# A graph network on one core: unit maps built inside the sort, foreign flags kept as bytes, loads split and reordered

## The chip, the cores and the metric

The kernel runs on one core of a Trainium2 chip. The metric is device time in microseconds (us) for one launch. Engines are called PE (TensorE), DVE (VectorE), ACT (ScalarE), POOL (GpSimd) and SP (SyncE, which here only issues DMA transfers). ACT and POOL issue transfers too.

## What is computed

A message-passing network over 6250 nodes with 48 features and 200,000 edges with 40 features each, cut to what matters:

```python
gate = silu(edge_attr @ F1W + F1b) @ F2W + F2b + (emb[z[src]] * (emb[z[dst]] @ adapt)).sum(-1)
msg = gate * h[dst] * (cw * mult[dst])[:, None]
h = ln(h + segment_sum(msg, src) / segment_sum(mult[dst], src))
for i in range(4):
    Q, K = ln(h @ Wq[i]), ln(h @ Wk[i])
    score = (Q[src] * K[dst]).sum(-1) + 0.1 * (edge_attr * Q[src][:, :40]).sum(-1) + logm[dst]
    es = exp(score - segment_max(score, src)[src])
    aggi = segment_sum(es / segment_sum(es, src)[src] * (h[dst] @ Wm[i]), src)
    h = ln(h + leaky(concat(h, aggi) @ Wu[i]))
```

A last graph convolution (a degree-normalised sum over `dst`, with weights `W1`) follows. All outputs are float32.

## The kernel before

Nodes lie in 50 blocks of 125. Edges are sorted on the chip so that a group of 128 x 4 edges touches one block of source nodes; there are 456 groups (`NG`), also taken in 228 pairs (`PAIRS`). The program is a row of stages, each written out per engine, with counting semaphores between the engines. Loops are unrolled over slots of buffers: `U` = 8 slots for groups, `R` = 6 for pairs.

- **Setup.** SP and ACT fill the record table `rec_d` with padding (4 transfers each, `fill_records`; 456 x 512 x 91 x 4 bytes, 85.0 MB in all). DVE and PE count edges per pair of blocks (49 chunks, DVE makes the masks of L654). From the counts come the tables `tab_g`, and from these, in 51 turns over `TW` (L720 to L728), the maps `moved`, which say where each unit of four edges lies. PE turns them over into `unit_of`.
- **Sort**, 391 steps (`STEPS`). Per step DVE makes block masks (`hots`), ranks and positions, and PE the running counts. DVE writes the target rows `idx`, and POOL scatters 4 x 128 records into `rec_d` (L1065).
- **Foreign stage** and then the **gate stage**, 456 groups each. In the gate stage DVE makes the one-hot `oh` of the own node, and from it `far_off` (L1352): 0 where the flag is set, -1e30 elsewhere, in bf16. ACT stores `oh` in the first half of a row of `yoh_d` and its transpose in `yohT_d`. SP stores `far_off` in the second half. Per group i SP loads the records, then stores `far_off` and `acc` of group i-4. Before it loads into a slot it waits on `slot_io` for all three stores of group i-8.
- **Four layers.** Each has a dense part, a stage of 456 groups that builds `xrow_d`, and the **pair stage** with 228 steps. In step i of the pair stage DVE makes products and scores of pair i, and ACT makes `masked` = `far_off` + score (8 ACTIVATEs, L1971). DVE takes maxima of pair i-1, PE spreads the maxima of pair i-2 over its edges (`gather_max`) and sums pair i-3, and ACT takes the exponentials of pair i-2. PE's `queries(i+1)` needs the load of `ohT2` and `own`. SP issues the loads of pair i once `l_agg` says that the sums of pair i-6 are made, in the order `ohT2`, two of `own`, `pair_oh`, all on one semaphore `y_in`.
- A message stage and a last summing stage, 456 groups each.

Of the kernel before, what the change touches and what calls it, by code (L numbers as in the profile page):

```python
# [7 lines left out]
BF16 = mybir.dt.bfloat16  # L8
ALU = mybir.AluOpType
# [44 lines left out]
TW = NB + 1  # L54
assert NG % U == 0 and PAIRS % R == 0 and NB * NP == N and NC_ * CH == NB and LONG % J == 0
# [52 lines left out]
def run_pairs(eng, body):  # L108

    rounds = (PAIRS - 1) // R  # L110
    for i in range(R):
        body(Pair(0, i), i)
    with eng.Fori(1, rounds) as t:
# [38 lines left out]
def build(nc, x, src, dst, ea, weight, z, mult, Wq, gq, bq, Wk, gk, bk, Wm, Wu, go, bo,  # L152
          F1W, F1b, F2W, F2b, gn, bn, emb, adapt, W1, b1, out):
    ctx = ExitStack()
    with ctx:
# [9 lines left out]
        def dram(name, shape, dt=F32):  # L165
# [15 lines left out]
        yoh_d = dram("yoh_d", [NG, P, 2 * EG], BF16)  # L181
# [106 lines left out]
        pair_oh = ([oh_t[:, s * G * 2 * EG:(s + 1) * G * 2 * EG] for s in range(2)]  # L288
                   + [wide_t[:, s * G * 2 * EG:(s + 1) * G * 2 * EG] for s in range(R - 2)])
        ohT2 = ([ohT_t[:, s * G * EG:(s + 1) * G * EG] for s in range(U // G)]  # L290
                + [more_t[:, (2 + s) * G * EG:(3 + s) * G * EG] for s in range(R - U // G)])
        pair_hots = [t.rearrange("p (g k j n) -> p k g j n", g=G, k=2, j=J) for t in pair_oh]
        far_off = [wide_t[:, s * EG:(s + 1) * EG] for s in range(U)]
# [34 lines left out]
        place_of = work[0:TG, 0:EG].rearrange("p (q n) -> p q n", q=J)  # L328
        moved = [work[0:TG, (1 + k) * EG:(2 + k) * EG].rearrange("p (q n) -> p q n", q=J) for k in range(2)]
        jump = rec_t[0:TG, 0:2 * EG].rearrange("p (k q n) -> p k q n", k=2, q=J)  # L330
# [3 lines left out]
        tab_g = [flat_o[0:TG, k * EG:k * EG + J * 2 * TW] for k in range(2)]  # L334
# [108 lines left out]
        with nc.Block() as block:  # L443
            @block.sync
            def _(sp):
# [20 lines left out]

                sp.wait_ge(fills, 1)
# [9 lines left out]
                sp.wait_ge(setup_s, 2)  # L477
                sp.dma_start(emb2_d, emb_sb[:, :]).then_inc(emb_out, 16)
# [17 lines left out]
            def _(pool):  # L496
# [3 lines left out]
                for k in range(2):  # L500
# [8 lines left out]
                pool.iota(place_of, pattern=[[TG * P, J], [1, P]], base=0, channel_multiplier=P,  # L509
                          allow_small_or_imprecise_dtypes=True).then_inc(consts, 1)  # L510
                pool.wait_ge(consts, 9)
# [16 lines left out]
            def _(pe):  # L528
                pe.wait_ge(consts, 11)
# [43 lines left out]
                pe.wait_ge(base_v, 6)  # L573
                for k in range(2):
                    for q in range(J):
                        mm = pe.transpose(p_mT[k][:, q * TG:(q + 1) * TG], moved[k][:, q, :], ident[0:TG, 0:TG])
                mm.then_inc(setup_p, 1)

            @block.scalar
            def _(act):  # L580
                act.wait_ge(fills, 1)
                fill_records(act, NG // 2, NG)
# [3 lines left out]
                act.activation(emb_sb[:, EMB:2 * EMB], p_x[0:NELEM, 256:256 + EMB], ACT.Copy).then_inc(setup_s, 1)  # L586

# [12 lines left out]
            def _(v):  # L600
# [18 lines left out]
                for s in range(R):  # L619
                    v.memset(arg[s][:, :], 0.0)  # L620
                v.memset(acc_t[:, :], 0.0)
                v.memset(blk_row[:, 0:1], -1.0)
                v.wait_ge(consts, 11)
# [81 lines left out]
                for k in range(2):  # L705
# [7 lines left out]
                    v.tensor_copy(moved[k], place_of)  # L713
                    v.drain()
                v.drain().then_inc(base_v, 1)
                v.wait_ge(setup_p, 10)
                for k in range(2):
                    v.tensor_copy(tab_g[k], p_t[k][0:TG, 0:J * 2 * TW])
                v.drain()
                for t in range(TW):  # L720
                    for k in range(2):
                        for q in range(J):
                            at = q * 2 * TW + t
                            v.tensor_scalar(jump[:, k, q, :], place_of[:, q, :], tab_g[k][:, at:at + 1],
                                            tab_g[k][:, at + TW:at + TW + 1], ALU.is_ge, ALU.mult)
                    v.drain()
# [568 lines left out]
        with nc.Block() as block:  # L1295
            @block.sync
            def _(sp):
# [24 lines left out]
                for i in range(NG - 4, NG):  # L1322
                    store(i, i % U)
# [1057 lines left out]
```

## Time and profile before

| | us |
|---|---|
| median of 3 runs | 15358.32 (15350.19 to 15367.17) |
| profiled execution, its own time | 15406.5 |
| its span | 15404.6 |

A row of a stretch has its start and end, its length, the busy us (and instructions) of PE, PE's weight loads, DVE, ACT and POOL, the granted TensorE clock as a share of full speed, the share of time that the 16 DMA engines were busy, and GB/s. A row of a timeline has its start, its us, engine, line, operation and, in brackets, how long the engine sat idle before it. A wait is named with what ended it. "SPq" and "ACTq" are the queues by which SP and ACT issue transfers.

### The profile page before, as it was taken

The numbers are of one execution on the slowest core, as the hardware profiler recorded it, in microseconds if no ns is written. First come the engines' busy times: TensorE is split into PE (matmuls) and PEld (weight loads), VectorE is DVE, ScalarE is ACT, GpSimd is POOL, SyncE is SP. The second block draws the span as 40 slices with busy tenths as digits, with TensorE's granted clock in tenths as the row PEclk, the third lists the DMA queues.
The fourth block names the chain that finished last, engine by engine and source line by source line (L and its number), as shares of the span: only waits on it lengthen the run. The fifth ranks groups of instructions, "written<-read, shape, count | busy, mean of one in ns | idle before, by whom it ended". The sixth has DMA issues, their size and how long they took to land. (4 is left out here: it accounts for less than half of the span.)

```text
span 15404.6 us, 517229 instructions
## 1 busy us (share of the span) xinstructions
PE 9337.5 (61%) x128847; PEld 7756.7 (50%) x128847; DVE 9759.7 (63%) x34746; ACT 6233.6 (40%) x20389; POOL 8357.2 (54%) x11661
## 2 busy tenths in 40 slices
PE   2288887665666646666556566466665566664543
PEld 1155554555666645555545555455555455553333
DVE  5766666666666662488742788525886438884566
ACT  0133333333333322466622666324665226663321
POOL 2377777443222217666547566276664466663775
PEclk7555555555555557655567555575555665555555
DMA  7244444998666649988779888599886898884976
GB/s 238 56 118 118 118 118 111 300 298 228 190 190 190 190 115 365 312 238 233 211 218 371 234 239 232 133 371 297 238 239 184 261 355 235 235 235 122 255 163 111
DMA packets 3504824, 3336.37 MB, mean 217 GB/s; under 512 B 1395956, under 2 KB 3019872, under 8 KB 3504340
## 3 DMA queue, kind: packets, MB, share of 16 engines
q1 hardware_dynamic: 2452813, 1800.50, 41.0%
q0 software_dynamic: 344288, 824.24, 20.2%
q10 hardware_dynamic: 707488, 708.92, 13.4%
q8 instruction: 98, 1.61, 0.0%
q14 instruction: 137, 1.11, 0.0%
HBM read 2288.89 MB, written 1043.04 MB: 216 GB/s over the span
## 5 line engine op out<-in xcount | busy, mean ns | idle before, releaser
L1699 POOL DMA_INDIRECT own<-far_d,idx x1824 | 1724.3, 945 | 1482.9 <-issue 1064.7
L1065 POOL DMA_INDIRECT rec_d<-rec,idx x1564 | 1554.4, 994 | 708.4 <-issue 476.7
L1971 ACT ACTIVATE meta<-big_a,score 128x128 f32<-128x128 bf16 x4864 | 1543.8, 388 | 229.1 <-DVE score L1803 227.8
L1733 POOL DMA_INDIRECT tab<-xrow_d,idx x1216 | 1173.5, 965 | 506.9 <-issue 402.8
L2065 PE MATMUL p_mT<-ident,meta 128*128 128x128 f32 x1824 | 623.6, 445 | 1106.7 <-DVE meta L1813 1106.7
L1337 POOL DMA_INDIRECT tab<-xrow_d,idx x456 | 432.0, 947 | 1478.6 <-DVE idx L1392 1425.4
L1479 PE MATMUL p_agg<-work,meta 128*128 128x49 f32 x3648 | 872.4, 414 | 588.0 <-DVE acc L1381 437.5
L1095 PE MATMUL p_t<-own,hots 125*128 125x98 bf16 x10944 | 843.3, 248 | 559.5 <-DMA own<-far_d,idx 217.8
L1479 PEld LDWEIGHTS p_agg<-work,meta 128*128 128x128 f32 x3648 | 812.0, 328 | 623.9 <-issue 623.9
L1095 PEld LDWEIGHTS p_t<-own,hots 125*128 125x128 bf16 x10944 | 723.3, 121 | 667.0 <-issue 659.9
L1083 DVE TENSOR_SCALAR hots<-row_iota,rec 128x128 bf16<-128x128 bf16 x3648 | 683.3, 262 | 510.2 <-DMA own<-ei_d 484.6
L1983 ACT ACTIVATE rec<-work 128x392 bf16<-128x392 f32 x912 | 483.2, 530 | 1072.6 <-DVE work L1832 1072.6
L1720 POOL TENSOR_TENSOR arg<-drop,peaks 125x2 f32<-125x2 f32 x912 | 426.4, 468 | 873.1 <-ACT parts L1960 873.1
L1780 DVE SCALAR_TENSOR_TENSOR tab<-rec,p_t 128x160 f32<-128x160 f32 x912 | 293.8, 322 | 944.6 <-PE p_t L1095 813.7
L1095 PE MATMUL p_agg<-own,hots 125*128 125x98 bf16 (+1 forms) x8208 | 647.7, 252 | 384.2 <-DMA own<-far_d 158.4
L2065 PEld LDWEIGHTS p_mT<-ident,meta 128*128 128x128 f32 x1824 | 263.5, 204 | 1225.0 <-issue 1208.8
L1095 PE MATMUL p_mg<-own,hots 125*128 125x98 bf16 (+1 forms) x8208 | 645.1, 251 | 366.9 <-DMA own<-far_d 157.4
L1971 ACT ACTIVATE meta<-hots,score 128x128 f32<-128x128 bf16 x2432 | 771.2, 388 | 168.8 <-DVE score L1803 168.3
L1095 PEld LDWEIGHTS p_agg<-own,hots 125*128 125x128 bf16 x8208 | 545.6, 125 | 483.2 <-issue 478.6
L1843 DVE TENSOR_TENSOR rec<-work,rec 128x392 bf16<-128x392 f32 x912 | 517.2, 567 | 422.0 <-ACT rec L1988 416.0
L1095 PEld LDWEIGHTS p_mg<-own,hots 125*128 125x128 bf16 x8208 | 544.3, 125 | 463.3 <-issue 459.5
L854 DVE SCALAR_TENSOR_TENSOR hots<-row_out,tab,below 128x128 bf16<-128x128 f32 (+3 forms) x1564 | 767.1, 545 | 0.0
(366 smaller groups left out, 27885.1 us busy)
## 6 DMA issues: line engine op xcount, KB each, us to landing
xrow_d<-tab ACTq DMA_DIRECT2D x1824, 196.0 KB
big_a<-yoh_d SPq DMA_DIRECT2D x608, 512.0 KB
hots<-xohT_d SPq DMA_DIRECT2D x1824, 128.0 KB
hots<-yohT_d SPq DMA_DIRECT2D x608, 256.0 KB
hots<-yoh_d SPq DMA_DIRECT2D x304, 512.0 KB
rec<-xea_d SPq DMA_DIRECT2D x1824, 80.0 KB
row_out<-keyT_d SPq DMA_DIRECT2D x391, 256.0 KB
rec<-rec_d SPq DMA_DIRECT2D x456, 182.0 KB
```

The source lines that it names most:

```text
L854: ins = v.scalar_tensor_tensor(out=equal(s, j)[0:w, :, 0:w], in0=keyT[u % KR][0:w, 0:j + 1, 0:w], scalar=keys[0:w, ds(i * J + j, 1)], in1= ...
L1065: pool.indirect_dma_start(out=rec_d[:, :], out_offset=bass.IndirectOffsetOnAxis(ap=idx[u][0:w, j:j + 1], axis=0), in_=rec_w[u][0:w, j, :], ...
L1083: ins = v.tensor_scalar(place[:, j, :], row_iota[:, :], tile[:, j, col:col + 1], None, ALU.is_equal)
L1095: mm = pe.matmul(bank[:, j * width:(j + 1) * width], hotT[0:NP, j * P:(j + 1) * P], table[0:NP, k * width:(k + 1) * width], start=(k == 0) ...
L1337: pool.indirect_dma_start(out=row_f[u][:, 0:J * GW], out_offset=None, in_=xgate_d[:, :], in_offset=bass.IndirectOffsetOnAxis(ap=idx[u][:, ...
L1479: mm = pe.matmul(p_agg[:, 0:VW], ohf[u % S][:, j, :], gvals[u % 2][:, j, :], start=(j == 0), stop=(j == J - 1))
L1699: pool.indirect_dma_start(out=own[u][:, :], out_offset=None, in_=far_rows, in_offset=bass.IndirectOffsetOnAxis(ap=idx[u][:, 2:3], axis=0)) ...
L1733: pool.indirect_dma_start(out=pair_f[u][:, g * J * KW:(g + 1) * J * KW], out_offset=None, in_=xrow_d[:, :], in_offset=bass.IndirectOffsetO ...
L1843: v.tensor_tensor(v3[s][:, 2], frest[s], v3[s][:, 1], ALU.subtract).then_inc(l_v3, 1)
L1971: act.activation(masked[s][:, j, :], pair_hots[u][:, 1, j // J, j % J, :], ACT.Identity, bias=score[u][:, j:j + 1]).then_inc(l_mask, 1)
L1983: act.activation(v3[s][:, 0], fvals[s], ACT.Copy).then_inc(l_vhi, 1)
L2065: mm = pe.transpose(p_mT[s][:, g * P:(g + 1) * P], tops[s][:, g, :], ident[:, :])
```

## The change

Five edits stand together.

1. The 51 turns that build the maps leave setup. They become `jumps`, a quarter turn each, called after the body of 200 of the 391 sort steps; four more quarter turns and the last two steps of the map's making stand near the end of the sort. Their tiles move to unused columns of `row_out_t`.
2. In setup ACT's `fill_records` stands behind its two small copies (`embT`, `emb_sb`) and not ahead of them, and SP's store of `emb2_d` stands ahead of its fills.
3. `far_off` is written as bytes (1 where the flag is not set), and `yoh_d` shrinks from 1024 to 768 bf16 columns a row. The mask in ACT multiplies by -1e30 as it reads. In the gate stage SP stores `far_off` and `acc` of group i-7, not of i-4.
4. In the pair stage SP issues `ohT2` and `own` of pair i once `l_mg` says that the maxima of pair i-6 are spread, and `pair_oh` of pair i-1 behind them, on a semaphore of its own. Stores come two pairs later. PE's `queries` no longer waits for `pair_oh`.
5. In the pair stage ACT takes the two columns of exponentials that POOL prepared by a subtraction (L1720) straight from `peaks` and `drop`; POOL's subtraction is gone. ACT's order changes: `middle` comes ahead of `highs`, and the 8 masks are split 2 and 6 around `middles`, not 4 and 4.

```diff
 # setup, SP and ACT
+                sp.wait_ge(setup_s, 2)
+                sp.dma_start(emb2_d, emb_sb[:, :]).then_inc(emb_out, 16)
                 sp.wait_ge(fills, 1)
...
-                act.wait_ge(fills, 1)
-                fill_records(act, NG // 2, NG)
                 act.wait_ge(setup_p, 1)
                 act.activation(embT[:, :], p_x[0:EMB, 0:NELEM], ACT.Copy).then_inc(setup_s, 1)
                 act.wait_ge(setup_p, 2)
                 act.activation(emb_sb[:, EMB:2 * EMB], p_x[0:NELEM, 256:256 + EMB], ACT.Copy).then_inc(setup_s, 1)
+                act.wait_ge(fills, 1)
+                fill_records(act, NG // 2, NG)
 # sort, DVE
+                def jumps(t, k, half):
+                    for q in range(2):
+                        at = (2 * half + q) * 2 * TW
+                        v.tensor_scalar(jump[:, q, :], place_of[:, 2 * half + q, :], tab_g[k][:, ds(t + at, 1)],
+                                        tab_g[k][:, ds(t + (at + TW), 1)], ALU.is_ge, ALU.mult)
+                    v.drain()
+                    to = moved[k][:, 2 * half:2 * half + 2, :]
+                    v.tensor_tensor(to, to, jump, ALU.add)
+                    v.drain()
...
+                with v.Fori(0, turns) as r:
+                    for u in range(U):
+                        body(r * U + (U + u), u)
+                        jumps(r * 2 + u // 4, u // 2 % 2, u % 2)
 # gate stage, SP and DVE
-                    if at_least(i, 4):
-                        store(i - 4, (u - 4) % U)
+                    if at_least(i, U - 1):
+                        store(i - U + 1, (u + 1) % U)
...
-                    sp.dma_start(yoh_d[ds(i, 1), :, EG:2 * EG].rearrange("a p c -> p (a c)"), far_off[u]).then_inc(slot_io[u], 16)
+                    sp.dma_start(yoh_d[ds(i, 1), :, EG:HOTS].rearrange("a p c -> p (a c)"), far_off[u]).then_inc(slot_io[u], 16)
...
-                    v.tensor_scalar(far_off[u], oh_t[:, u * EG:(u + 1) * EG], BIG, -BIG, ALU.mult, ALU.add).then_inc(g_far, 1)
+                    v.tensor_scalar(far_off[u].bitcast(I8), oh_t[:, u * EG:(u + 1) * EG], -1.0, 1.0, ALU.mult, ALU.add).then_inc(g_far, 1)
 # pair stage, SP
-                            sp.wait_ge(l_agg, i + base - R + 1)
+                            sp.wait_ge(l_mg, i + base - R + 1)
...
+                    def load_hots(i, u):
+                        if at_least(i, R):
+                            sp.wait_ge(l_agg, i + base - R + 1)
+                            sp.sem_inc(held, 1)
                         sp.dma_start(pair_oh[u].rearrange("p (a n) -> p a n", a=G),
-                                     yoh_d[ds(i * G, G), :, :].rearrange("a p n -> p a n")).then_inc(y_in[u], 16)
+                                     yoh_d[ds(i * G, G), :, :].rearrange("a p n -> p a n")).then_inc(y_hot[u], 16)
...
                         load(i, u)
-                        if at_least(i, R):
-                            store(i - R, u)
+                        if at_least(i, 1):
+                            load_hots(i - 1, (u - 1) % R)
+                        if at_least(i, R + 2):
+                            store(i - R - 2, (u - 2) % R)
 # pair stage, POOL and ACT
-                        pool.tensor_tensor(arg[u][0:NP, GJ:GJ + G], drop[s][:, :], peaks[0:NP, ds(i * G + 1, G)], ALU.subtract)
...
-                            act.activation(masked[s][:, j, :], pair_hots[u][:, 1, j // J, j % J, :], ACT.Identity,
+                            act.activation(masked[s][:, j, :], far[u][j // J][:, j % J, :], ACT.Identity, scale=-BIG,
                                            bias=score[u][:, j:j + 1]).then_inc(l_mask, 1)
...
-                        act.activation(es[u][:, :], arg[u][:, :], ACT.Exp).then_inc(l_es, 1)
+                        for g in range(G):
+                            act.activation(es[u][0:NP, GJ + g:GJ + g + 1], peaks[0:NP, ds(i * G + (1 + g), 1)], ACT.Exp,
+                                           bias=drop[u % 2][:, g:g + 1], scale=-1.0)
+                        act.activation(es[u][:, 0:GJ], arg[u][:, 0:GJ], ACT.Exp).then_inc(l_es, 1)
```

Three places show what the edits make of the queues. The first is SP in the loop of the gate stage, here before, from one load to the wait ahead of the next. `rec` and `own` are the loads, `yoh_d<-big_a` is the store of `far_off`, and `slot_io4` counts the stores of slot 4.

```order
L1101 ISA [waits slot_io3,g_vals,l_neg]
L1307 DMA rec<-rec_d 128x364
L1308 DMA own<-ei_d 128x96
L1315 ISA [waits g_far]
L1315 DMA yoh_d<-big_a 128x512
L1318 ISA [waits g_acc]
L1318 DMA acc_d<-acc 128x49
L1101 ISA [waits slot_io4,g_vals,l_neg]
```

The same place now.

```order
L1126 ISA [waits slot_io5,g_vals,l_neg]
L1332 DMA rec<-rec_d 128x364
L1333 DMA own<-ei_d 128x96
L1340 ISA [waits g_far]
L1340 DMA yoh_d<-big_a 128x256
L1343 ISA [waits g_acc]
L1343 DMA acc_d<-acc 128x49
L1126 ISA [waits slot_io6,g_vals,l_neg]
```

In the body that loads slot 5 the store is now that of slot 6 (group i-7), and the next wait is on `slot_io6`: it waits for the store just issued. Before, the store was that of group i-4, and four bodies lay between it and the wait for its slot.

The second place is DVE in the sort, now, from the last instruction of one step (`idx`) to the masks of the next (`hots`); `row_out<-row_out` are the three instructions of `jumps`. Before, the `hots` rows came right behind `idx`.

```order
L867 TENSOR_TENSOR idx<-work 128x4 [waits sent0,s_rank,s_place]
L895 ISA
L895 REGISTER_ALU
L895 TENSOR_SCALAR row_out<-row_out 114x128
L895 ISA
L895 TENSOR_SCALAR row_out<-row_out 114x128
L899 TENSOR_TENSOR row_out<-row_out 114x256
L827 ISA [waits hist]
L827 TENSOR_TENSOR hots<-blk_iota,tab 128x200
```

Two compares and one addition now stand ahead of `hots`, which PE waits for.

The third place is SP in the loop of the pair stage, before.

```order
L1662 ISA [waits l_agg]
L1662 DMA hots<-yohT_d 128x2x512
L1666 DMA own<-own_d 128x147
L1666 DMA own<-own_d 128x147
L1667 DMA big_a<-yoh_d 128x2x1024
L1673 ISA [waits l_acc]
L1673 DMA acc_d<-acc 128x2x49
```

And now.

```order
L1689 ISA [waits l_mg]
L1689 DMA hots<-yohT_d 128x2x512
L1693 DMA own<-own_d 128x147
L1693 DMA own<-own_d 128x147
L1699 ISA [waits l_agg]
L1699 DMA hots<-yoh_d 128x2x768
L1705 ISA [waits l_acc]
L1705 DMA acc_d<-acc 128x2x49
```

The transfer of `yoh_d` is a quarter smaller, belongs to the pair before, and has a wait of its own; the first wait is for an earlier event.

## Rows read from the trace of the kernel before

**Rows 1.** Busy time by stretch: end of the fills, gate stage, first pair stage.

```profile
172.00:222.00 50.00, 25.80 (x523) 23.91 (x524) 43.02 (x25) 7.85 (x10) 0.00 (x0) 0.64 1.04 351
...
3679.00:5595.00 1916.00, 1243.51 (x10944) 1182.11 (x10944) 1302.18 (x5920) 659.12 (x1824) 432.01 (x456) 0.50 0.66 189
...
6389.00:7672.00 1283.00, 797.29 (x16758) 699.29 (x16759) 1028.55 (x2719) 858.37 (x2957) 802.93 (x1590) 0.50 0.82 233
```

**Rows 2.** Timeline of setup: start, us, engine, line, operation, idle before.

```profile
2.37 169.86 ACTq L384 DMA_DIRECT2D rec_d<-hots  x4
...
178.98 1.83 DVE L654 TENSOR_TENSOR big_a<-blk_iota,tab 128x1600 bf16<-128x1600 bf16 x1 [108.58 <-PE p_agg L549]
...
222.09 39.05 SPq L472 DMA_DIRECT2D msg_d<-fill_m  x1
...
342.31 0.27 SPq L487 DMA_DIRECT2D blk_d<-blk_g  x1
```

**Rows 3.** Timeline of setup, two of the 51 turns of the maps.

```profile
368.45 2.15 DVE L724 TENSOR_SCALAR rec<-work,own_out 114x128 f32<-114x128 f32 x8
...
372.11 2.28 DVE L724 TENSOR_SCALAR rec<-work,own_out 114x128 f32<-114x128 f32 x8
```

**Rows 4.** Timeline of the sort, one step, DVE and PE.

```profile
1503.18 0.64 DVE L846 TENSOR_TENSOR hots<-blk_iota,tab 128x200 bf16<-128x200 bf16 x2
...
1503.97 0.59 PE L1012 MATMUL p_mg<-identb,hots 128*50 128x128 bf16 x4 [0.88 <-DVE hots L846]
...
1507.39 0.37 DVE L871 TENSOR_TENSOR work<-p_mT,hots 128x200 f32<-128x200 f32 x1 [1.56 <-PE p_mT L1033]
...
1508.32 0.64 DVE L846 TENSOR_TENSOR hots<-blk_iota,tab 128x200 bf16<-128x200 bf16 x2
```

**Rows 5.** Groups of instructions: POOL's scatter in the sort; busy, mean ns, idle.

```profile
L1065 POOL DMA_INDIRECT rec_d<-rec,idx x1564 | 1554.4, 994 | 708.4 <-issue 476.7 <-DVE idx L886 231.4 <-DMA rec_d<-rec,idx 0.3
```

**Rows 6.** Timeline of the gate stage: one body of SP, and DVE.

```profile
4605.56 0.35 SPq L1307 DMA_DIRECT2D rec<-rec_d  x1
4606.10 0.35 SPq L1308 DMA_DIRECT2D own<-ei_d  x1
4606.72 0.36 SPq L1315 DMA_DIRECT2D yoh_d<-big_a  x1
4608.03 0.36 SPq L1318 DMA_DIRECT2D acc_d<-acc  x1
4609.03 0.74 DVE L1083 TENSOR_SCALAR hots<-row_iota,rec 128x128 bf16<-128x128 bf16 x4 [1.16 <-DMA own<-ei_d]
4609.69 0.35 SPq L1307 DMA_DIRECT2D rec<-rec_d  x1
```

**Rows 7.** Transfers by line: KB each, median us from issue to landing.

```profile
agg_in<-acc_d SPq DMA_DIRECT2D x150, 24.5 KB, 1.7
```

**Rows 8.** Timeline of the first pair stage: DVE's products of seven successive pairs.

```profile
7016.00 0.56 DVE L1797 TENSOR_TENSOR meta<-rec,p_own 128x392 f32<-128x392 f32 x1
7021.02 0.56 DVE L1797 TENSOR_TENSOR meta<-rec,p_x 128x392 f32<-128x392 f32 x1
7027.97 0.56 DVE L1797 TENSOR_TENSOR meta<-tab,p_own 128x392 f32<-128x392 f32 x1 [0.73 <-issue]
...
7049.57 0.56 DVE L1797 TENSOR_TENSOR meta<-rec,p_own 128x392 f32<-128x392 f32 x1
```

**Rows 9.** Timeline there: ACT's `highs`, a load of `yoh_d`, PE's `queries`.

```profile
7001.15 0.53 ACT L1983 ACTIVATE rec<-work 128x392 bf16<-128x392 f32 x1 [1.04 <-DVE work L1832]
...
7020.26 0.38 SPq L1667 DMA_DIRECT2D hots<-yoh_d  x1
...
7025.27 1.16 PE L2055 MATMUL p_own<-own,hots 125*128 125x49 bf16 x24 [1.31 <-DMA hots<-yoh_d]
```

**Rows 10.** What PE waited for ahead of `queries` (L2055): us, times.

```profile
  DMA big_a<-yoh_d: 251.9, 217
  DMA hots<-yoh_d: 233.4, 168
```

More of the change, by code:

```diff
@@ L105, in round, with run_pairs @@
         return self.turn + self.at // R
-def run_pairs(eng, body):
+def run_pairs(eng, body, first=1):
     rounds = (PAIRS - 1) // R
-    for i in range(R):
-        body(Pair(0, i), i)
-    with eng.Fori(1, rounds) as t:
+    for i in range(first * R):
+        body(Pair(0, i), i % R)
+    with eng.Fori(first, rounds) as t:
         for u in range(R):
@@ L908, in _ @@
                 v.tensor_tensor(c_parts[0][:, 2, :], c_left[0], c_parts[0][:, 1, :], ALU.subtract).then_inc(c_low, 1)
-                run_steps(v, body, STEPS)
+                def jumps(t, k, half):
[7 more added lines that the diff above has]
+                    v.drain()
+                turns = (TW - 1) // 2
+                main = (STEPS - 1) // U * U
+                for i in range(U):
+                    body(i, i)
+                v.wait_ge(consts, 13)
+                with v.Fori(0, turns) as r:
+                    for u in range(U):
+                        body(r * U + (U + u), u)
+                        jumps(r * 2 + u // 4, u // 2 % 2, u % 2)
+                with v.Fori(U + turns * U, main - U + 1, U) as i:
+                    for u in range(U):
+                        body(i + u, u)
+                for k in range(2):
+                    for half in range(2):
+                        jumps(TW - 1, k, half)
+                    v.tensor_scalar(moved[k], moved[k], float(PAD_UNIT if k else PAD_UNIT - 1), None, ALU.min)
+                v.drain().then_inc(base_v, 1)
+                for i in range(main, STEPS):
+                    body(i, i % U)
+                v.wait_ge(setup_p, 11)
+                for k in range(2):
+                    v.tensor_copy(unit_of[k][:, :], key_bank[2 * k][:, 0:NG])
+                v.drain()
             @block.scalar
@@ L1054, in _ @@
                 run_steps(pe, body, STEPS)
+                pe.wait_ge(base_v, 6)
+                pe.wait_ge(s_eaT, STEPS)
+                for k in range(2):
+                    for q in range(J):
+                        mm = pe.transpose(key_bank[2 * k][:, q * TG:(q + 1) * TG], moved[k][:, q, :], ident[0:TG, 0:TG])
+                mm.then_inc(setup_p, 1)
             @block.gpsimd
             def _(pool):
+                for to in [place_of] + moved:
+                    pool.iota(to, pattern=[[TG * P, J], [1, P]], base=0, channel_multiplier=P,
+                              allow_small_or_imprecise_dtypes=True).then_inc(consts, 1)
                 def body(i, u):
@@ L1321, in _ @@
                 run_steps(sp, body, NG)
-                for i in range(NG - 4, NG):
+                for i in range(NG - U + 1, NG):
                     store(i, i % U)
@@ L2002, in step @@
                         if now:
[L2003 removed]
+                            mask(i, u, range(2, GJ))
                         if two:
```

85 lines of the change are left out of this document (33 added, 52 removed).

## The prediction

> **What bounds the kernel now.** I read the page first, and then the table of busy time by stretch, since no one engine bounds the whole: the program is a row of stages, and each has its own bound. Three groups of stages are touched.
>
> The table of stretches gives two lengths to start from [rows 1]. The gate stage takes 1916 us for 456 groups, about 4.18 us a group, with DVE busy 1302 us of it and the DMA engines 0.66. The first pair stage takes 1283 us for 228 pairs, 5.63 us a pair. Its busiest engine is DVE with 1029 us, the DMA engines are busy 0.82. So neither stage is bound by an engine's work.
>
> The timeline of setup shows an order of queues [rows 2]. ACT spends 170 us on issuing its fills, from 2.37 on. PE's count waits behind ACT's small copies, and DVE, which builds the masks of the count, stands still for 108.6 us until 178.98. SP then comes to `blk_d` at 342.3, right behind the count's end. The maps follow, a turn each 3.66 us (two rows of 51), 187 us in all [rows 3].
>
> The timeline of the sort shows a chain between two engines [rows 4]. PE waits 0.88 us for `hots`; its matmuls then fill the time until DVE, after 1.56 us of idle, takes the positions at 1507.39; the next `hots` starts at 1508.32, a step later by 5.14 us. What DVE does between 1507.39 and `hots` lies on this chain. POOL's scatters run beside it with 4 x (0.994 + 0.305 of issue) = 5.20 us a step [rows 5]. Chain and POOL are level.
>
> In the gate stage DVE waits for the load of `own` (1.16 us in the row shown) [rows 6]. SP issues that load late, since it stands behind `acc` of group i-4.
>
> In the pair stage the products of DVE show the rhythm [rows 8]. Six pairs take 33.57 us, a clean step takes 5.02, and the six thus hold 3.4 us of stalls. The first pair of a turn of the loop takes 6.95 us, of which 0.73 is the loop's own. The rest is a wait: a load of `yoh_d` issued at 7020.26 lets PE's `queries` start at 7025.27, after 1.31 us of idle [rows 9]. Over the four layers PE waited 251.9 + 233.4 = 485 us for such loads [rows 10].
>
> **The change part by part.** The terms are made against the profiled execution, 15406.5 us.
>
> *Setup, order of the fills.* The fills are 85.0 MB, and the end of the fills ran at 351 GB/s [rows 1]: 242 us. Both queues now start them at about 41 us, behind the small copies, so they end near 283 us instead of 262. DVE's count no longer waits: without its 108.6 us of idle it ends near 342 - 109 = 233. SP is held by its own fills until about 284 and comes to `blk_d` there instead of at 342.3: minus 57 us. POOL's gathers of the embedding start earlier and stay covered by SP's wait.
>
> *Setup, the maps.* The 51 turns leave: minus 187 us.
>
> *Sort.* A `jumps` is two compares and one addition of half the columns. Eight compares take 2.15 us [rows 3], 0.27 each, so two take about 0.6 with the end of the last. The rest of the turn's 3.66, 1.51, goes to two additions of 512 columns with the drains around them, 0.75 each; one of half the columns I take at 0.5. With 0.1 for the register work of the offsets that is 1.2. It stands between `idx` and `hots`, on the chain, so 200 steps go from 5.14 to 6.34: plus 240 us. Nothing hides it, for POOL has no backlog to spare in those steps. The last quarter turns, the copies of `unit_of` and PE's transposes add 8. Bounds: 1.0 us (an addition at exactly half) gives 208, 1.45 (a little more for each register operation) gives 298. So the maps are moved, not removed: setup and sort together come to minus 244 plus 248, about nothing.
>
> *Gate stage.* The wait for `acc` of group i-4 goes, which held SP back. But SP now issues the store of `far_off` for the very slot whose next load it waits to issue. Each body of SP thus holds a whole round trip: from the store's issue to its landing (L), then 1.05 us from the end of `acc`'s issue to the load of `rec`, the same instructions as now, then 1.16 us from `rec` to the store [rows 6]. That is L + 2.2. No row shows the landing of this store. Below stands 1.7 us, a transfer of 24.5 KB by itself [rows 7]. Above stands 2.93 us, from the issue of `own` at 4606.10 to DVE's release at 4609.03 [rows 6], a transfer queued behind 182 KB of records, as this store is. I take the middle, 2.3, since the store shrinks from 128 to 64 KB and the records are half drained when it is issued. A group then takes 4.5 us instead of 4.17: plus 150 us. The bounds give 3.9 (minus 120 us) and 5.15 (plus 445). A slower `far_off` on DVE is covered by 1.16 us of idle.
> The Trainium skill, "DMA: Bandwidth & Descriptors" (Anatomy of one DMA), puts a fixed cost of about 2.0 us on every transfer, most of it the receipt from the target memory, which the semaphore must wait for. By it L would be 2.15 for 64 KB and the term plus 80. It speaks against this edit: a queue that waits for its own last store can't hide that cost.
>
> *Pair stage, loads.* SP issues `ohT2` and `own` a step earlier and `queries` no longer waits for `pair_oh`, which the masks need only a step later. A load landed about 5.0 us after its issue [rows 9]; the new lead is over two steps, 10 us. So the waits of PE go. What remains of the 3.4 us in six pairs is the loop's own 0.73, of which I count 0.7. Gain 2.7 us for six pairs, 152 times over four layers: minus 410 us. Bounds: all 3.4 us gone, 517; half of it, 258. The four layers' 485 us of PE's waits lie between. SP's issue work in a pair rises by one wait. `pair_oh` shrinks by a quarter, which can't raise the 0.82.
>
> *Pair stage, POOL and ACT.* POOL loses one operation a pair (L1720) and is not the bound, with 803 us of 1283 busy [rows 1]. ACT gets two ACTIVATEs of one column, each well below the 0.53 of the 392 columns in the row [rows 9], I take 0.2 each, and `middle` now waits for POOL ahead of `highs`; both lie in the 1.04 us that ACT idles ahead of `highs` [rows 9]. If that cover is gone they cost up to 0.3 us a pair, 270 us. The masks in two parts of 2 and 6 leave the sum of 8 masks and `middles` as it was between `scores` and the next `higher`, so a clean step stays at 5.02. I take nothing.
>
> The sum: -57 - 187 + 248 + 150 - 410 = -256, so 15406.5 becomes 15150. The median stands 48 us below that execution: 15358 - 256 = 15102 us.
>
> **The rivals.**
>
> *Slower: the round trip decides.* SP's body with the store's landing takes 5.1 us or more. For it: the row of 2.93 us, the nearest in its place in the queue. Against it: half the bytes. The other terms come to -406 us, or 0.89 us a group, so this decides from L = 2.87 on, with the pair stage as forecast. With L at 3.2 the group takes 5.4, plus 560, and the kernel 15358 + 154 = 15510. With a pair stage at its lower bound of 258 it decides from L = 2.53 on; at L = 2.7 that gives 15358 + 77 = 15435.
>
> *The pair stage keeps its stalls.* The loop's own delays, ACT's longer exponentials and new waits for `row_in` take the place of the loads, and only 150 us come back. Against it: the waits named in the rows are the loads' and none but 0.73 is the loop's. The time is 15358 - 256 + 260 = 15362, no change.
>
> *The round trip is short.* L is 1.9 and SP's body 4.1, as fast as now; the time is 15358 - 256 - 180 = 14922.
>
> *The maps are hidden in the sort.* POOL or PE would have to set the step with 1.2 us to spare. Rows 4 show PE waiting for `hots` in each step, so this is unlikely; it would give 15102 - 230 = 14872.
>
> **How the numbers follow.** Forecast (L near 2.3, stalls gone) 0.50; round trip decides 0.20; stalls kept 0.10; short round trip 0.15; maps hidden 0.05. The forecast's own range is 14980 to 15260. For 8 in 10 I reach down to 14900, near the short round trip, and up to 15420, which takes in the kept stalls and the beginning of the slower case. A measurement here tells about 0.2% (31 us) from no change. Faster: 0.50 + 0.15 + 0.05 + 0.03 of the kept stalls = 0.73. Same: 0.06. Slower: 0.21, nearly all of it the round trip.
>
> **What would show it.** In setup no wait of DVE near 108 us, and the sort beginning near 400 instead of 641. In the sort 200 steps near 6.3 us and then 5.15 again. In the gate stage SP's loads at an even 4.5 us, nothing between the store's issue and its landing but waiting, and DVE waiting longer for `own`. In the pair stage no wait of PE for `yoh_d` and six pairs in about 31 us. The prediction is wrong if the gate stage's groups take over 5 us, if six pairs still take over 32.5 us, or if ACT no longer idles ahead of `highs`.

## The result, and the profile after

The changed kernel takes 15243.53 us (median of 4 runs, 15232.22 to 15253.03) where the kernel before, run beside it, takes 15362.11 (4 runs, 15350.19 to 15367.17). The ratio is 0.9924, with a 95% interval of 0.9906 to 0.9941: 119 us faster. The forecast was 256 us faster, 15102. The direction and the range held, the size did not: less than half of the forecast gain came.

To say where it went, stages are compared. One point first. The profiled execution of before that the prediction rests on took 15406.5 us, 44 above the median it was measured with later. A further profile of the same kernel (`before_ref`, below) took 15353.95 (span 15353.2) and stands beside the medians. So its stages are the ones to subtract from. The stages below are read from first to last instruction of a line: the ranks in the sort, the load of `rec` in the gate stage, the masks in the pair stages.

| stage, us | before, first profile | before_ref | after | after - before_ref | forecast |
|---|---|---|---|---|---|
| start to first rank of the sort | 642 | 639 | 405 | -234 | -244 |
| sort | 2026 | 2028 | 2311 | +283 | +248 |
| foreign stage | 1011 | 1011 | 1010 | -1 | 0 |
| gate stage | 1900 | 1897 | 2096 | +199 | +150 |
| gate stage to last stage | 9158 | 9117 | 8747 | -370 | -410 |
| of these, the four pair stages | 5077 | 5050 | 4679 | -371 | -410 |
| last stage and end | 668 | 661 | 660 | -1 | 0 |
| whole | 15405 | 15353 | 15230 | -123 | -256 |

All four edits did what the prediction says, each in its direction. All four sizes missed to the same side, by 10, 35, 49 and 40 us.

The busy time by stretch of the profile after shows sort, gate stage and first pair stage (columns as in [rows 1]).

```profile
405.00:2717.00 2312.00, 1662.80 (x10935) 1053.82 (x10936) 1609.54 (x6473) 733.70 (x2735) 1589.65 (x1557) 1.00 0.40 103
3727.00:5823.00 2096.00, 1265.46 (x10867) 1177.74 (x10868) 1337.97 (x5887) 655.85 (x1814) 430.83 (x456) 0.50 0.58 158
6635.00:7805.00 1170.00, 785.45 (x16697) 717.51 (x16697) 1035.82 (x2710) 924.79 (x3402) 744.09 (x1351) 0.50 0.84 228
```

The same stretches of `before_ref`:

```profile
639.00:2667.00 2028.00, 1663.25 (x10934) 1053.95 (x10934) 1384.79 (x5855) 733.08 (x2735) 1547.22 (x1556) 0.50 0.45 117
3678.00:5575.00 1897.00, 1233.65 (x10866) 1172.48 (x10867) 1295.48 (x5881) 654.67 (x1813) 430.62 (x456) 0.50 0.65 190
6393.00:7651.00 1258.00, 793.59 (x16702) 697.76 (x16702) 1024.59 (x2711) 856.54 (x2949) 795.80 (x1577) 0.50 0.80 236
```

The gate stage is the one to look at: no engine is busier by more than 43 us, yet it is 199 us longer, and the DMA engines fell from 0.65 to 0.58. Something waits.

**Setup.** The timeline of SP in the profile after answers to [rows 2].

```profile
238.62 51.85 SPq L481 DMA_DIRECT2D msg_d<-fill_m  x1
...
296.71 0.77 SPq L494 DMA_DIRECT2D blk_d<-blk_g  x1
```

SP comes to `blk_d` at 296.7 where it came at 342.3. That is 45 us, not 57: the queue is held by its fills until 290.5, where I had 284, and 6 us of small transfers follow. What DVE waited for in this stretch of the profile after: us, times, the longest.

```profile
DVE blk_i L698 <- DMA drow<-blk_d: 86.4, 2, 80.9
```

The wait of 108.6 us is gone. DVE is done with its count and what follows it at 223 us, where I had 233, and waits for `blk_d`, so SP's fills now set when the sort begins.

**Sort.** The timeline of DVE in the sort after, one step.

```profile
904.87 0.37 DVE L852 TENSOR_TENSOR work<-p_mT,hots 128x200 f32<-128x200 f32 x1 [1.57 <-PE p_mT L1048]
905.27 0.36 DVE L858 TENSOR_REDUCE work<-work 128x4 f32<-128x200 f32 x1
905.55 0.19 DVE L847 TENSOR_TENSOR hots<-work,hots 50x50 bf16<-50x50 f32 x1
905.67 0.16 DVE L867 TENSOR_TENSOR idx<-work 128x4 int32<-128x4 f32 x1
905.84 0.60 DVE L895 TENSOR_SCALAR row_out<-row_out 114x128 f32<-114x128 f32 x2
906.51 0.43 DVE L899 TENSOR_TENSOR row_out<-row_out 114x256 f32<-114x256 f32 x1
907.14 0.64 DVE L827 TENSOR_TENSOR hots<-blk_iota,tab 128x200 bf16<-128x200 bf16 x2 [0.20 <-issue]
...
911.35 0.37 DVE L852 TENSOR_TENSOR work<-p_mT,hots 128x200 f32<-128x200 f32 x1 [1.56 <-PE p_mT L1048]
```

A step takes 6.48 us where it took 5.14 [rows 4]. DVE still idles 1.57 us for PE's positions, unchanged: the whole `jumps` (905.84 to 907.14 with its gap, the rows of L895 and L899) was put on the chain, beside that idle time and not into it. It costs 1.34 us, not 1.2, and 200 x 1.34 + 8 is 276.

**Gate stage.** The timeline of SP there, which answers to [rows 6].

```profile
4601.66 0.36 SPq L1332 DMA_DIRECT2D rec<-rec_d  x1
4602.20 0.36 SPq L1333 DMA_DIRECT2D own<-ei_d  x1
4602.90 0.36 SPq L1340 DMA_DIRECT2D yoh_d<-big_a  x1
4603.51 0.36 SPq L1343 DMA_DIRECT2D acc_d<-acc  x1
4606.35 0.35 SPq L1332 DMA_DIRECT2D rec<-rec_d  x1
```

And what SP waited for in the whole gate stage after: us, times, the longest.

```profile
SPq L1326 <- DMA yoh_d<-big_a: 583.0, 421, 2.8
SPq L1342 <- DVE acc L1406: 1.5, 1, 1.5
```

SP issues the store of `far_off` at 4602.90 and then waits for that same store, in 421 of 456 groups. The mean group takes 2096 / 455 = 4.61 us. By the prediction's own count (landing plus 2.2) the store lands in 2.4 us, where I took 2.3. The mean over the steps between 3900 and 5550 us, from the store's issue to the end of SP's wait, is 2.40 us too.

The 2.2 was a little short as well. In the rows above the store stands 1.24 us behind the load of `rec`, where I had 1.16. My 1.05 us from the end of `acc`'s issue to the next load is not read from the body that [rows 6] shows, which has 1.30. It is read from the body before that one:

```profile
4604.15 0.36 SPq L1318 DMA_DIRECT2D acc_d<-acc  x1
```

From the end of this issue, 4604.51, to the load at 4605.56 are 1.05 us. In the profile after 1.01 us pass from the end of the wait to the load.

**Pair stage.** DVE's products of seven successive pairs after answer to [rows 8].

```profile
7094.11 0.56 DVE L1831 TENSOR_TENSOR meta<-tab,p_own 128x392 f32<-128x392 f32 x1 [0.72 <-issue]
7098.87 0.56 DVE L1831 TENSOR_TENSOR meta<-tab,p_x 128x392 f32<-128x392 f32 x1
7104.02 0.56 DVE L1831 TENSOR_TENSOR meta<-tab,p_own 128x392 f32<-128x392 f32 x1
7109.11 0.56 DVE L1831 TENSOR_TENSOR meta<-tab,p_x 128x392 f32<-128x392 f32 x1
...
7124.93 0.56 DVE L1831 TENSOR_TENSOR meta<-tab,p_own 128x392 f32<-128x392 f32 x1 [0.72 <-issue]
```

Six pairs take 30.82 us; the prediction had 33.57 - 2.7 = 30.87. That they agree so well is in part luck: a clean step takes near 5.08 us and not 5.02, and the step from 7094.11 takes only 4.76. What PE waited for ahead of `queries` in the four layers after:

```profile
PE p_own L2092 <- DMA own<-own_d: 39.5, 4, 10.4
PE p_x L2092 <- DMA own<-own_d: 5.4, 4, 1.9
```

Of the 485 us in [rows 10] 45 are left, and none of them is for `yoh_d`.

One of the prediction's own signs of being wrong did come. ACT no longer idles ahead of `highs` (L2021). Its idle time now stands ahead of `middle` (L1994), where it waits for POOL, and `highs` follows at once.

```profile
7101.00 0.21 ACT L1994 ACTIVATE parts<-below_hi 125x2 bf16<-125x2 f32 x1 [0.72 <-POOL below_hi L1751]
7101.11 0.51 ACT L2021 ACTIVATE rec<-work 128x392 bf16<-128x392 f32 x1
```

So the cover that the two small ACTIVATEs were to lie in has changed. Whether that costs anything is what `act_old` asks, below.

### The profile page after: what moved, and what is told of

The parts are those of the page before. It is cut to its first block and busy times, and to the rows that moved or that the text cites. A ratio compares the mean times of both kernels' runs of the same rounds, so it can differ in the third digit from the quotient of the medians.

```text
span 15230.4 us, 521639 instructions
## 1 busy us (share of the span) xinstructions
PE 9330.2 (61%) x128847; PEld 7845.7 (52%) x128847; DVE 9892.6 (65%) x34846; ACT 6509.1 (43%) x22213; POOL 8239.3 (54%) x10751
## 5 line engine op out<-in xcount | busy, mean ns | idle before, releaser
L1090 POOL DMA_INDIRECT rec_d<-rec,idx x1564 | 1597.1, 1021 | 760.7 <-issue 429.7
L2005 ACT ACTIVATE meta<-big_a,score 128x128 f32<-128x128 int8 x4864 | 1542.0, 388 | 174.4 <-DVE score L1837 174.4
L1767 POOL DMA_INDIRECT tab<-xrow_d,idx x1216 | 1219.5, 1003 | 478.4 <-POOL idx L1742 268.5
L1362 POOL DMA_INDIRECT tab<-xrow_d,idx x456 | 430.8, 945 | 1671.8 <-DVE idx L1417 1618.2
L2005 ACT ACTIVATE meta<-hots,score 128x128 f32<-128x128 int8 x2432 | 770.1, 387 | 166.3 <-DVE score L1837 110.1
L1975 ACT ACTIVATE tab<-p_t 128x232 f32<-128x232 f32 x912 | 332.7, 365 | 1054.7 <-DVE tab L1814 975.8
L1842 DVE TENSOR_TENSOR meta<-meta 128x512 f32<-128x512 f32 x912 | 640.0, 702 | 200.7 <-ACT meta L2005 200.7
L933 ACT ACTIVATE hots<-p_mg 50x512 bf16<-50x512 bf16 x391 | 231.1, 591 | 1168.1 <-PE p_mg L1027 1166.1
```

The lines of the kernel that those rows point to most:

```text
L1090: pool.indirect_dma_start(out=rec_d[:, :], out_offset=bass.IndirectOffsetOnAxis(ap=idx[u][0:w, j:j + 1], axis=0), in_=rec_w[u][0:w, j, :], ...
L1362: pool.indirect_dma_start(out=row_f[u][:, 0:J * GW], out_offset=None, in_=xgate_d[:, :], in_offset=bass.IndirectOffsetOnAxis(ap=idx[u][:, ...
L1767: pool.indirect_dma_start(out=pair_f[u][:, g * J * KW:(g + 1) * J * KW], out_offset=None, in_=xrow_d[:, :], in_offset=bass.IndirectOffsetO ...
L1842: v.tensor_tensor(four[:, :, 0:2, :], four[:, :, 0:2, :], four[:, :, 2:4, :], ALU.max).then_inc(l_two, 1)
L1975: act.activation(row[u][:, :, RBF:KW], far_bank[u % 4][:, 0:J * KW].rearrange("p (j c) -> p j c", j=J)[:, :, RBF:KW], ACT.Copy).then_inc(x ...
L2005: act.activation(masked[s][:, j, :], far[u][j // J][:, j % J, :], ACT.Identity, scale=-BIG, bias=score[u][:, j:j + 1]).then_inc(l_mask, 1)
```

## The experiments

The time of before moved a little between sessions: 15411 us in the session of `again_before`, `far6`, `far4` and `jumps_idle`, 15359 and 15357 in the two others, each on another chip. So each ratio is against before in its own session.

### A second and a third profile of before

The kernel is unchanged (`again_before` in the first session, `before_ref` in the third).

> The kernel before once more, for a second profile of it. Its first profiled execution took 15406.5 us, 44 above its median. Theory: that excess lies in one stage whose step jitters from run to run (pair stage or gate stage), and a second profile at about 15360 shows the same stage some 40 us shorter; the stage differences that I read (setup -236, sort +285, gate +195, four layers -410) then shift by that in one place. Rival: the excess is spread evenly, and every stage is 0.3% shorter.

Measured: 15408.03 us, ratio 0.9998 [0.9989, 1.0008] against a before of 15411.36. Its stages are those of the first profile within 2 us, except the stretch between gate stage and last stage, 5 us less.

> The kernel before a third time, to have its stages on the chip of these three runs. If the chip is the faster one (before near 15360): the four layers are 15 to 50 us shorter than the 9155 of its first two profiles, the other stages within 5 us.

Measured: 15353.95 us, ratio 1.0000 [0.9991, 1.0010]. The layers are 9117, 41 us below the first profile and 27 of them in the pair stages. PE waited 461.8 us for `yoh_d` ahead of `queries` in them. The other stages are within 4 us, and the last stage with the end of the program 7 less.

So the first profile looks like one from the slower session, and its excess sits mostly in the layers. Whether the chip or something else of the session makes the difference, no run tells. It is no even 0.3%. A gain read from that profile's pair stages was read 27 us too large, and subtracting the 48 us from the whole did not take that out of the term.

### The gate stage: how far the store stands behind

```diff
-                    if at_least(i, U - 1):
-                        store(i - U + 1, (u + 1) % U)
+                    if at_least(i, 6):
+                        store(i - 6, (u - 6) % U)
```

and the tail from `NG - 6`. The second kernel has 4 in place of 6, as before.

> After, but in the gate stage SP stores far_off and acc of group i-6, not i-7. Theory (SP's body holds a whole round trip of the store, since it waits next for the store it has just issued): one body then lies between the store and the wait for it, the step falls from 4.6 us to between 3.7 and 4.1, the gate stage from 2095 to 1700-1880 us, and the kernel is 210 to 390 us faster than after (14850 to 15030). Rival 1 (the bytes, or the slower far_off on DVE, made the step long): the gate stage stays at 2095. Rival 2 (the wait for acc is what matters, as before): about 1900, 195 us faster.

> After, but in the gate stage SP stores far_off and acc of group i-4 as before, with the bytes kept. Theory: SP waits for acc again and not for its own store, the gate stage returns to 1900 us plus or minus 25 and the kernel is about 195 us faster than after (15050). Rival (bytes and DVE's longer far_off cost the 195): the stage stays near 2095 and the time at 15243.

Measured: `far6` 14710.82 us, ratio 0.9543 [0.9527, 0.9559]; `far4` 15094.8 us, ratio 0.9794 [0.9778, 0.9810]. SP's loads of `rec` in each, with their first and last start; first `far4`, then `far6`:

```profile
L1332 SPq DMA_DIRECT2D rec<-rec_d x456: 333/355/358, 3730.9 to 5654.6; - x152
```

```profile
L1332 SPq DMA_DIRECT2D rec<-rec_d x456: 333/354/363, 3730.2 to 5269.0; - x152
```

The gate stage takes 1924 us with the store at i-4, 2096 at i-7, and 1539 at i-6. The waits of SP over the stage say why, first `far4`, then `far6`:

```profile
SPq L1342 <- DVE acc L1406: 405.6, 374, 5.8
```

```profile
SPq L1342 <- DVE acc L1406: 7.1, 4, 2.3
SPq L1326 <- DMA yoh_d<-big_a: 1.5, 2, 1.1
```

At i-4 SP waits for `acc`, at i-7 for its own last store, at i-6 for neither. The busy time of the stage in `far6`:

```profile
3730.00:5269.00 1539.00, 1200.01 (x10836) 1163.74 (x10836) 1334.06 (x5869) 653.14 (x1808) 438.68 (x456) 0.50 0.83 215
```

DVE is now busy 1334 of 1539 us, 0.87, and SP's body is almost all issuing. The stage is shorter than my lowest expectation (1700), since I had not seen that both waits could go at once. With them gone DVE waits for `own` in 53 groups, where it did in 447. The rival that bytes or the slower `far_off` made the stage long is out as the main cause. That part was not tested alone; it may hold the 27 us by which `far4` stands above before's 1897.

### The sort: the same work inside DVE's idle time

```diff
                     if more:
                         left(i + 1, (u + 1) % U)
+                    if turn is not None:
+                        jumps(*turn)
                     pick(i, u)
...
-                        body(r * U + (U + u), u)
-                        jumps(r * 2 + u // 4, u // 2 % 2, u % 2)
+                        body(r * U + (U + u), u, (r * 2 + u // 4, u // 2 % 2, u % 2))
```

> After, but in the sort each jumps stands inside the body, between left(i+1) and pick(i), where DVE idles 1.57 us for PE's positions, and not behind idx. Theory (a jumps of 1.34 us costs its whole length only because it stands between idx and hots): 200 steps return from 6.48 to 5.15-5.4 us, the sort takes 2040 to 2100 us in place of 2311, the kernel is 210 to 270 us faster than after (14975 to 15035). Rival (DVE's and POOL's work in these steps or their shared access sets the step, wherever jumps stands): the sort stays above 2250 and the gain is under 60 us.

Measured: 15013.47 us, ratio 0.9738 [0.9721, 0.9754]. The sort takes 2036 us. The timeline of DVE in one step:

```profile
902.49 0.20 DVE L843 TENSOR_TENSOR work<-p_agg,hots 50x50 f32<-50x50 f32 x1
902.62 0.60 DVE L897 TENSOR_SCALAR row_out<-row_out 114x128 f32<-114x128 f32 x2
903.30 0.42 DVE L901 TENSOR_TENSOR row_out<-row_out 114x256 f32<-114x256 f32 x1
904.25 0.37 DVE L852 TENSOR_TENSOR work<-p_mT,hots 128x200 f32<-128x200 f32 x1 [0.53 <-PE p_mT L1049]
904.65 0.36 DVE L858 TENSOR_REDUCE work<-work 128x4 f32<-128x200 f32 x1
904.93 0.19 DVE L847 TENSOR_TENSOR hots<-work,hots 50x50 bf16<-50x50 f32 x1
905.05 0.19 DVE L867 TENSOR_TENSOR idx<-work 128x4 int32<-128x4 f32 x1
905.66 0.64 DVE L827 TENSOR_TENSOR hots<-blk_iota,tab 128x200 bf16<-128x200 bf16 x2 [0.42 <-issue]
```

The idle time ahead of L852 fell from 1.57 to 0.53 us: `jumps` now lies in it. The sort is 8 us longer than before's 2028. So 275 of the 283 us were due to the place of `jumps`, not to its work. Those 8 are the number that I had for the quarter turns and transposes at the end.

### The pair stage: the loads as before

```diff
-                            sp.wait_ge(l_mg, i + base - R + 1)
+                            sp.wait_ge(l_agg, i + base - R + 1)
...
-                                     yoh_d[ds(i * G, G), :, :].rearrange("a p n -> p a n")).then_inc(y_hot[u], 16)
+                                     yoh_d[ds(i * G, G), :, :].rearrange("a p n -> p a n")).then_inc(y_in[u], 16)
...
-                        pe.wait_ge(y_in[u], KEYED[u] + after_pair(48, l, i))
+                        pe.wait_ge(y_in[u], KEYED[u] + after_pair(64, l, i))
```

`pair_oh` is issued right behind `own` again, and the stores stand at i-R.

> After, with SP's loads of the pair stage as before: all four wait for l_agg of pair i-6, on one semaphore, queries waits for all, stores six pairs late. The bytes and ACT's and POOL's new work stay. Theory (the four layers' gain is the loads' alone): the layers go from about 8750 back to 9100 to 9160, plus 350 to 410 us. Rival 1 (the smaller pair_oh already shortens the landing): plus 200 to 300. Rival 2 (the gain is ACT's new order and the loads hardly matter): under plus 100.

Measured: 15398.9 us, ratio 1.0028 [1.0019, 1.0038]. The layers take 8910 us, the pair stages 4846. After, run again in the same session (`after_again`), has 8753 and 4681.

> The kernel after once more, on the chip of the three runs below, so that stages are compared on one chip. Theory: with setup -234, sort +283, gate +195 and the layers -386 (as far4 and the second profile of before show them on one chip) it stands 115 to 145 us below before. Rival (the two first profiles are from chips that differ only by a factor): nothing but a factor common to all stages moves.

Measured: 15242.98 us, ratio 0.9921 [0.9904, 0.9937], which is 116 us below before.

So undoing the loads cost 156 us and not 350 to 410; it lies between the ranges of the two rivals as well. With the old loads the smaller `pair_oh` had already brought most of the way from 5050 to 4846, and I had counted it at nothing. The new work and order of ACT and POOL stand in this kernel too. `act_old` below puts them at some 10 us, but behind the new loads; behind the old ones they were not taken back. PE's waits for `yoh_d` ahead of `queries` were 248 us there, against 462 in `before_ref`; the two largest in `loads_old`:

```profile
PE p_x L2084 <- DMA big_a<-yoh_d: 125.8, 242, 1.5
PE p_own L2084 <- DMA hots<-yoh_d: 75.9, 86, 10.9
```

### The flags at full width

```diff
-HOTS = EG + EG // 2
+HOTS = 2 * EG
...
-        far_off = [wide_t[:, s * EG // 2:(s + 1) * EG // 2] for s in range(U)]
+        far_off = [wide_t[:, s * EG:(s + 1) * EG] for s in range(U)]
```

and no `bitcast` to bytes at the two places that read and write them.

> After, with the flags kept as bf16 (1 or 0, ACT still scales): a row of yoh_d has 1024 columns again, the store in the gate stage 128 KB and the load of a pair 512 KB. All else as after. In the four layers, of the 400 us that loads and bytes brought together, the old loads with bytes kept about 243. Theory A (the two overlap: loads issued early enough hide the larger transfer as well): the layers stay within 40 us of after's 8750. Theory B (they add: the larger load costs its time wherever it is issued): plus 150 to 260 us. In the gate stage the store stands in SP's round trip: if its landing depends on its size, the stage goes from 2097 to 2180-2280 us; if it is a fixed cost, it stays within 30 us of 2097.

Measured: 15256.29 us, ratio 0.9934 [0.9918, 0.9951]. The pair stages take 4684 us against 4679 and 4681 in the two profiles of after. Theory A holds: bytes and the new order of loads each take off part of the same wait, and once the loads are early the bytes add nothing measurable. The stretch of the first pair stage:

```profile
6653.00:7823.00 1170.00, 784.96 (x16686) 717.14 (x16687) 1036.09 (x2710) 925.14 (x3401) 744.42 (x1348) 0.50 0.87 254
```

It is 1170 us, as in after, with the DMA engines at 0.87 in place of 0.84.

The gate stage takes 2109 us against 2096 and 2099 in the two profiles of after. SP still waits for its last store, now 128 KB.

```profile
SPq L1326 <- DMA yoh_d<-big_a: 628.9, 448, 3.6
```

Twice the bytes cost at most 13 us in 455 groups, under 0.03 us each. Even that is not clear of the spread: `jumps_idle`, whose gate stage is that of after, took 2112. So the landing of this store hardly follows its bytes. My reason for the middle value, that the store shrinks from 128 to 64 KB, had no weight. The Trainium skill, "DMA: Bandwidth & Descriptors" (Anatomy of one DMA), puts most of a transfer's fixed cost of about 2.0 us in the receipt from the target memory. Its figures are for a transfer issued by GpSimd, and SP issues this one. A landing of 2.40 us that hardly follows the bytes fits such a cost. But the store also stands behind 182 KB of records, and no run tells the two apart. By the Trainium skill's transfer part 64 KB more would add 0.15 us, some 68 us by an estimate over 455 groups, and the run shows at most 13.

### POOL's and ACT's work as before

```diff
-                        for g in range(G):
-                            act.activation(es[u][0:NP, GJ + g:GJ + g + 1], peaks[0:NP, ds(i * G + (1 + g), 1)], ACT.Exp,
-                                           bias=drop[u % 2][:, g:g + 1], scale=-1.0)
-                        act.activation(es[u][:, 0:GJ], arg[u][:, 0:GJ], ACT.Exp).then_inc(l_es, 1)
+                        act.activation(es[u][:, :], arg[u][:, :], ACT.Exp).then_inc(l_es, 1)
```

with POOL's subtraction back, `middle` behind `highs`, and the masks 4 and 4.

> After, with POOL's subtraction, ACT's single exponential of 10 columns and ACT's old order (middle behind highs, masks 4 and 4) back in the pair stage. Theory (these edits are worth nothing, as I took them): within 60 us of after (the layers' 912 steps at 5.08 us change by under 0.07). Rival 1 (the two small ACTIVATEs and the later masks cost what shows as 5.08 in place of 5.02 a step): 50 to 270 us faster than after. Rival 2 (the new order carries part of the layers' gain): over 60 us slower than after.

Measured: 15227.66 us, ratio 0.9911 [0.9895, 0.9928], 15 us below `after_again`. The pair stages take 4671 us, 8 to 10 less than in the two profiles of after. So this edit is worth nearly nothing, as the sum had it, and what there is of it is a loss. The exponentials are no reason for the step of 5.08 us.

### The order of the fills as before

```diff
-                sp.wait_ge(setup_s, 2)
-                sp.dma_start(emb2_d, emb_sb[:, :]).then_inc(emb_out, 16)
                 sp.wait_ge(fills, 1)
...
+                act.wait_ge(fills, 1)
+                fill_records(act, NG // 2, NG)
                 act.wait_ge(setup_p, 1)
```

> After, with the old order of setup: ACT's fills ahead of its two small copies, SP's store of emb2_d behind its fills. Theory: DVE's count again stands still for about 108 us and blk_d moves from behind SP's fills to behind the count; the sort begins 50 to 60 us later (at 466 to 476 in place of 416) and the kernel is that much slower than after. Rival (with the maps gone from setup the wait is covered elsewhere): the sort begins within 10 us of 416.

Measured: 15326.79 us, ratio 0.9980 [0.9971, 0.9990]. The sort begins at 486 us in place of 405: 81 us later, where 57 was forecast. DVE's waits in that stretch:

```profile
DVE big_a L653 <- PE p_agg L553: 109.0, 1, 109.0
DVE row_out L724 <- DMA HA<-emb_d,z_sb: 37.6, 1, 37.6
```

The first is the wait of [rows 2]. The second is new: the gathers of the embedding, which stood under the maps as long as these were made in setup. The 45 us of `blk_d` and these 37.6 make the 81. So the new order of fills is worth more once the maps have left. The 187 us of the maps would have given only 639 - 486 = 153 without it.

### Both improvements together

The first has `jumps` inside the body and the store at i-6. The second has the store at i-5 and also POOL's and ACT's work as before.

> After, with the store of the gate stage at group i-6 and jumps between left(i+1) and pick(i). Theory: the two gains lie in different stages and add. On the other chip the gate stage at i-6 took 1539 us where after took 2096, and the sort with jumps inside took 2036 where after took 2311: minus 557 and minus 275, so 832 us less than after, about 14410 to 14450. Rival (something that both feed, the clock or the foreign stage, takes some back): above 14500.

> The kernel with both improvements, but with the store of the gate stage at group i-5, and with POOL's and ACT's old work and order in the pair stage. Theory (two steps between store and wait are enough at i-6, and the wait for acc reaches back at i-5 only in part): the gate stage takes 1530 to 1650 us; ACT's old order gives 15 us; together 14390 to 14520 on a chip where before takes 15360. Rival (at i-5 SP is held by acc nearly as at i-4): the gate stage above 1800, time above 14650.

Measured: `both` 14404.07 us, ratio 0.9376 [0.9360, 0.9391]; `both5_act` 14383.93 us, ratio 0.9367 [0.9351, 0.9382]. The gains add: sort 2036 us in both, gate stage 1531 and 1534. Both times lie some 6 us below what was expected. At i-5 SP waits hardly longer for `acc` than at i-6:

```profile
SPq L1343 <- DVE acc L1407: 12.0, 9, 4.4
```

The best kernel is 973 us faster than before and some 860 faster than the change as it was made.

## Why the prediction was off

The mechanism of the four large terms held, and the four were mis-sized to the same side. That sizing is the step that failed, most of all in the gate stage: its landing L, in the body of L + 2.2, was put at 2.3 us and measured 2.40, and the stage grew by 199 us, not 150.

*Order of the fills, maps out of setup: -244 forecast, -234 measured.* The mechanism held. SP is held by its fills until 290.5, not 284, which with the small transfers behind it makes 45 of the 57 us. That POOL's gathers would stay covered was right, and `fills_old` shows that they are covered only with the new order of the fills.

*Sort: +248 forecast, +283 measured.* "It stands between `idx` and `hots`, on the chain" was right, and `jumps_idle` shows that it was the place alone. The term mis-sized was the `jumps` itself, 1.34 us for 1.2. Two compares take 0.60 as I had them, the addition 0.43 and not 0.5, but two gaps of register work and of `drain` stand beside them, about 0.3 where I counted 0.1. What makes up the last 7 us between 276 and 283 was not looked for.

*Gate stage: +150 forecast, +199 measured.* That SP's body would hold a round trip of its own store was right, as `far6` shows: one body more between store and wait takes 557 us off. The term mis-sized is L, 2.4 us for 2.3, and 0.1 us is 46 us here. The 1.24 us from `rec` to the store, for which I had 1.16, adds a smaller part, and 1.01 for 1.05 takes half of that back. A choice between 1.7 and 2.93 was bound to be that loose. `wide_flags` shows that bytes, by which I leaned to the middle, don't decide it.

*Pair stage, loads: -410 forecast, -371 measured.* The waits went and six pairs take 30.82 us. The step that failed is that I multiplied one turn, 33.57 us, by 152. The mean over the four stages is 5077 / 152 = 33.4 in the same profile and 33.2 in `before_ref`. That alone is 26 and then another 27 us. Against it stands that the stages came out at 4679 us, 13 less than 152 times the 30.87 forecast. A second statement was right in its result only: the bytes "can't raise the 0.82" and count for nothing. Behind the old loads they bring some 205 us (with ACT's and POOL's new work in it, which was not parted from them there), behind the new ones 5. Both edits take off the wait for `yoh_d`.

*POOL and ACT: 0 forecast.* Right in size, by `act_old` within 15 us. The reason given was not: the two ACTIVATEs were to lie in ACT's idle time ahead of `highs`, and that idle time went. ACT waits 0.72 us for POOL ahead of `middle` in its place. Nor did a clean step stay at 5.02 us; it takes 5.08. What makes the 0.06 is open.

Together: 10 + 35 + 49 + 39 = 133 us, the distance between -256 and the -123 of the table. Four terms were off to one side by 4 to 33%, and gains of 654 us stood against losses of 398, so that a total of 256 halved. The range held, though it did not take in the bounds of every term: the gate stage at its lower bound alone gives 15102 - 270 = 14832, below its 14900.

Of the rivals none decided. The round trip did not reach 2.87 us, nor did it stay at 1.9; the pair stage did not keep its stalls, and the maps were not hidden.

## What to carry to other kernels

Before an issuing queue is freed from one wait, count how many of its own bodies lie between each store and the wait for it. With none between, a whole landing of 2.4 us stands in every step; with one, almost nothing, and here both that wait and the old one go. Work that is put into a loop should go where its engine idles for another one: the same 1.3 us cost 275 us over 200 steps behind `idx` and 8 ahead of `pick`. A net forecast out of large terms of both signs is only as good as the sum of their errors; a term read from one turn is checked against the length of its stage before it is multiplied.

## What the runs showed of the hardware

The granted TensorE clock was 1.00 (2.4 GHz) all through the sort in the profile after, and 0.50 (1.2 GHz) in `far6`, whose sort has the same code. The stretch of the sort in `far6`:

```profile
408.00:2719.00 2311.00, 1662.59 (x10935) 1052.44 (x10936) 1607.91 (x6470) 733.48 (x2735) 1591.43 (x1557) 0.50 0.42 103
```

The length, 2311 us, is the same, and so is PE's busy time (1662.8 and 1662.6 us). The idle time of PE ahead of `hots` is 2.33 us in a step of each. Whatever clock the record grants, this stage with its small matmuls took the same time. In `far6` the clock had fallen between 30 and 172 us, in which PE was busy for 58 us. In the profile after PE was busy for 59 us in the same stretch and the clock stayed at 1.00, so PE's work does not tell why.

The landing of a store for which its queue waits came to 2.40 us for 64 KB, issued behind loads of 182 and 24 KB, with under 0.03 us more for 128 KB.
